# One-hots, indices and copies of a streaming stage on ScalarE instead of VectorE

## What was changed

ScalarE makes every one-hot, in two steps: Abs(place - iota) for each tile into a new buffer, and then one Relu(1 - distance) over the quad or the triple. It also makes the gather indices and copies the slots' two extra columns into the tables for later stages. Two biases that VectorE added are now added by TensorE as a matmul of a row of ones with the bias row, and ScalarE copies the results out of PSUM. VectorE keeps the additions, which are interleaved in another order (low half, slot, high half), the counts and the norms; it loads all of a quad's slot block numbers at once. The buffers of one-hots stay at two and three, the leads at three and two quads and two groups.

```diff
+        dist = sc.sb("dist", [P, QUAD, P])
+        slot_dist = sc.sb("slot_dist", [P, TRIPLE, P])
+        ones = sc.sb("ones", [P, P])
...
-        idx_set, gathered, hot_set, summed, sum_added = (sc.sem_each(n, SLOTS) for n in (
-            "idx_set", "gathered", "hot_set", "summed", "sum_added"))
-        slots_in = sc.sem_each("slots_in", 2)
-        slot_hot_set, slot_summed = (sc.sem_each(n, GROUPS) for n in ("slot_hot_set", "slot_summed"))
-        slot_added = sc.sem_counted("slot_added", GROUP_TURN)
+        idx_set, gathered, dist_set, hot_set, summed, low_added, sum_added = (sc.sem_each(n, SLOTS) for n in (
+            "idx_set", "gathered", "dist_set", "hot_set", "summed", "low_added", "sum_added"))
+        slots_in, slots_kept = (sc.sem_each(n, 2) for n in ("slots_in", "slots_kept"))
+        slot_dist_set, slot_hot_set, slot_summed = (sc.sem_each(n, GROUPS) for n in (
+            "slot_dist_set", "slot_hot_set", "slot_summed"))
+        slot_added = sc.sem_each("slot_added", GROUP_TURN)
...
+                wait(sp, slots_kept[h], it.before(d))
...
-                    ins = pe.matmul(mid_ps[:, 0, :], turned[:, i, :], w_first[:, i, :], start=(i == 0), stop=(i == 2))
-                ins.then_inc(first_made, 1)
+                    pe.matmul(mid_ps[:, 0, :], turned[:, i, :], w_first[:, i, :], start=(i == 0), stop=False)
+                pe.matmul(mid_ps[:, 0, :], ones[0:1, :], b_all[0:1, :], start=False, stop=True).then_inc(first_made, 1)
...
-                pe.matmul(qkv_ps[:], normed_t[:], w_qkv[:], start=True, stop=True).then_inc(qkv_made, 1)
+                pe.matmul(qkv_ps[:], normed_t[:], w_qkv[:], start=True, stop=False)
+                pe.matmul(qkv_ps[:], ones[0:1, :], b_qkv[0:1], start=False, stop=True).then_inc(qkv_made, 1)
...
-            act.wait_ge(made, n_made)
+            def index(it, d, k):
+                wait(act, gathered[k], it.before(d, 16 * QUAD))
+                act.activation(gat_idx[:, k, :], sh.src_cols[:, quad_tiles(it, d, k)], ACT.Copy).then_inc(idx_set[k], 1)
+
+            def spread(it, d, k):
+
+                wait(act, *freed(hot_set, k, 1, it, d))
+                for u in range(QUAD):
+                    ins = act.activation(dist[:, u, :], sh.iota[:], ACT.Abs, scale=-1.0,
+                                         bias=sh.rel_cols[:, quad_tile(it, d, k, u)])
+                ins.then_inc(dist_set[k], 1)
+                wait(act, dist_set[k], it.after(d))
+                wait(act, *freed(summed, k, 2, it, d))
+                act.activation(hot[:, k % 2], dist[:], ACT.Relu, scale=-1.0, bias=ones[:, 0:1]).then_inc(hot_set[k], 1)
+
+            def slot_spread(it, d, g):
+
+                h, first = g // per_half, g % per_half * TRIPLE
+                wait(act, slots_in[h], it.after(d, 16))
+                wait(act, *freed(slot_hot_set, g, 1, it, d))
+                for u in range(TRIPLE):
+                    ins = act.activation(slot_dist[:, u, :], sh.iota[:], ACT.Abs, scale=-1.0,
+                                         bias=slots[:, h, first + u, D + 1:D + 2])
+                ins.then_inc(slot_dist_set[g], 1)
+                wait(act, slot_dist_set[g], it.after(d))
+                wait(act, *freed(slot_summed, g, 3, it, d))
+                act.activation(slot_hot[:, g % 3], slot_dist[:], ACT.Relu, scale=-1.0, bias=ones[:, 0:1])\
+                    .then_inc(slot_hot_set[g], 1)
+
+            def keep(it, h):
+                at = slot_tiles(it, 0, h)
+                wait(act, slots_in[h], it.after(0, 16))
+                act.activation(sh.slot_low[:, at], slots[:, h, :, D + 1], ACT.Copy)
+                act.activation(sh.slot_edge[:, at], slots[:, h, :, D + 2], ACT.Relu).then_inc(slots_kept[h], 1)
...
+            def first_out(it, d):
+                wait(act, first_made, it.after(d))
+                wait(act, y_set[0], it.before(d))
+                act.activation(first[:], mid_ps[:, 0, :], ACT.Copy).then_inc(first_set[0].sem, 1)
...
+            def qkv_copy(it, d):
+                wait(act, qkv_made, it.after(d))
+                wait(act, q_stored, it.before(d, 16))
+                wait(act, kv_stored, it.before(d, 48))
+                act.activation(qkv_out[:], qkv_ps[:], ACT.Copy).then_inc(qkv_set, 1)
...
             def turns(it, slot_work, more, bp, sums):
-                if bp:
-                    at_block(bp, lambda it, d: norm2.roots(act, eps, it, d), -2)
-                    at_block(bp, means)
-                    at_block(bp, lambda it, d: norm1.roots(act, eps, it, d), -1)
-                    at_block(bp, turned_out)
-                    at_block(bp, normed_out, -2)
-            run_sum_blocks(act, turns, dict(), counts=(-3, -2, -1, 1))
+                last = isinstance(it.q, int) and it.q == TURNS - 1
+                for k in range(SLOTS):
+                    if sums:
+                        go_ahead(it, last, k, index, 3)
+                        go_ahead(it, last, k, spread, 2)
+                    if slot_work:
+                        for g in GROUPS_AT[k]:
+                            d, gg = (g + 2) // GROUPS, (g + 2) % GROUPS
+                            if more or not d:
+                                slot_spread(it, d, gg)
+                    if slot_work and k % 2:
+                        keep(it, k // 2)
+                    if bp and k == 0:
+                        at_block(bp, lambda it, d: norm2.roots(act, eps, it, d), -2)
+                        at_block(bp, first_out, -1)
+                        at_block(bp, qkv_copy, -3)
+                    if bp and k == 1:
+                        at_block(bp, means)
+                    if bp and k == 2:
+                        at_block(bp, lambda it, d: norm1.roots(act, eps, it, d), -1)
+                    if bp and k == 3:
+                        at_block(bp, turned_out)
+                        at_block(bp, normed_out, -2)
+            act.wait_ge(ready, 3)
+            start_ahead(act, index, 3)
+            start_ahead(act, spread, 2)
+            for g in range(2):
+                slot_spread(Pass(act, 0), 0, g)
+            act.wait_ge(made, n_made)
+            run_sum_blocks(act, turns, dict(dmas=(0, 1, 2), several=((16 * QUAD, 0), (16 * QUAD, 1))),
+                           counts=(-3, -2, -1, 1), dmas=(-3,), several=((48, -3),))
...
-            def index(it, d, k):
-                wait(dve, gathered[k], it.before(d, 16 * QUAD))
-                dve.tensor_scalar(gat_idx[:, k, :], sh.src_cols[:, quad_tiles(it, d, k)], 0.0, None, ALU.max)\
-                    .then_inc(idx_set[k], 1)
-
-            def spread(it, d, k):
-                wait(dve, *freed(summed, k, 2, it, d))
-                dve.tensor_tensor(hot[:, k % 2], sh.iota[:, None, :].to_broadcast([P, QUAD, P]),
-                                  sh.rel_cols[:, quad_tiles(it, d, k), None].to_broadcast([P, QUAD, P]),
-                                  ALU.is_equal).then_inc(hot_set[k], 1)
-
-            def add(it, k, low, high):
+            dve.memset(ones[:], 1.0).then_inc(ready, 1)
+
+            def add_low(it, k, low):
                 wait(dve, summed[k], it.after())
+                wait(dve, *freed(low_added, k, 1, it))
+                to = in_sum[0:HALF, bass.ds(low, 1), :].rearrange("p o c -> p (o c)")
+                dve.tensor_tensor(to, to, sum_ps[k % 2][0:HALF, 0:ROW], ALU.add).then_inc(low_added[k], 1)
+
+            def add_high(it, k, high):
                 wait(dve, *freed(sum_added, k, 1, it))
-                to = in_sum[0:HALF, bass.ds(low, 1), :].rearrange("p o c -> p (o c)")
-                dve.tensor_tensor(to, to, sum_ps[k % 2][0:HALF, 0:ROW], ALU.add)
                 to = in_sum[HALF:P, bass.ds(high, 1), :].rearrange("p o c -> p (o c)")
                 dve.tensor_tensor(to, to, sum_ps[k % 2][HALF:P, 0:ROW], ALU.add).then_inc(sum_added[k], 1)
-            def slot_spread(it, d, g):
-                h, u = g // per_half, g % per_half * TRIPLE
-                if g % per_half == 0:
-                    wait(dve, slots_in[h], it.after(d, 16))
-                    at = slot_tiles(it, d, h)
-                    dve.tensor_scalar(sh.slot_low[:, at], slots[:, h, :, D + 1], 0.0, None, ALU.add)
-                    dve.tensor_scalar(sh.slot_edge[:, at], slots[:, h, :, D + 2], 0.0, None, ALU.max)
-                wait(dve, *freed(slot_summed, g, 3, it, d))
-                dve.tensor_tensor(slot_hot[:, g % 3], sh.iota[:, None, :].to_broadcast([P, TRIPLE, P]),
-                                  slots[:, h, u:u + TRIPLE, D + 1:D + 2].to_broadcast([P, TRIPLE, P]),
-                                  ALU.is_equal).then_inc(slot_hot_set[g], 1)
-
-            def slot_add(it, g, blocks):
+            def slot_add(it, g, u, block):
                 wait(dve, slot_summed[g], it.after())
-                for u in range(TRIPLE):
-                    wait(dve, *freed(slot_added, g * TRIPLE + u, 1, it))
```

(75 more changed lines are left out.)

## What the kernel has to compute

```python
def _L0_gnn_ref(x, edge_index, W_s2d, b_s2d, W_d2s, b_d2s, W_self, b_self):
    ...
    agg_s2d = _mean_aggregate(x[src], dst, n)
    agg_d2s = _mean_aggregate(x[dst], src, n)
    out = x @ W_self + b_self + (1.0 - ALPHA) * (agg_s2d @ W_s2d + b_s2d) + ALPHA * (agg_d2s @ W_d2s + b_d2s)
...
x = _layernorm(x + _L0_gnn_ref(x, edge_index, ...), axis=-1)
...
    x_norm = _layernorm(x, g1, be1)
    q = (x_norm @ Wq + bq).reshape(num_nodes, NH, HD)
    k = (x_norm @ Wk + bk).reshape(num_nodes, NH, HD)
    v = (x_norm @ Wv + bv).reshape(num_nodes, NH, HD)
```

## The kernel as it stood

| what | value |
| --- | --- |
| time, median of 3 runs | 9343.24 us (9332.7 to 9353.0) |
| the profiled execution's own time | 9342.85 us |
| its span | 9340.9 us |
| VectorE busy | 5638.4 us (60%), 18812 instructions |
| ScalarE busy | 1053.0 us (11%), 3242 instructions |
| GpSimd busy | 6628.3 us (71%), 6743 instructions |
| TensorE matmul busy | 5667.7 us (61%), 27549 instructions |
| first and last gather of the streaming stage start at | 2315.7 and 4903.0 us |

### One profiled run, no edit

The page is one execution under the profiler, slowest core; times in us unless marked ns, Lnnn a source line. Parts: engine busy times, 40 slices in busy tenths (PEclk is TensorE's granted clock), DMA queues, the critical chain, the costliest instruction groups (busy, mean ns, idle before and its releaser), DMA issues. The chain is left out here.

```text
span 9340.9 us, 135926 instructions
## 1 busy us (share of the span) xinstructions
PE 5667.7 (61%) x27549; PEld 4912.5 (53%) x27550; DVE 5638.4 (60%) x18812; ACT 1053.0 (11%) x3242; POOL 6628.3 (71%) x6743
## 2 busy tenths in 40 slices
PE   4877777776656655556555556555554455555555
PEld 3766766775555555555543444444443454455454
DVE  6555555555766666666655776776775455555554
ACT  0111111111000000000001111111110011111111
POOL 3777777777766666666666777777776777777776
PEclk9667666665777777777767877777875556665565
DMA  7444454454443433444335666666663222222222
GB/s 187 132 132 132 132 133 131 133 132 116 107 107 105 108 105 106 107 107 107 106 87 135 157 157 159 156 157 158 157 156 92 55 58 58 58 58 58 58 58 50
DMA packets 1179153, 1052.50 MB, mean 113 GB/s; under 512 B 293987, under 2 KB 1016119, under 8 KB 1178311
## 3 DMA queue, kind: packets, MB, share of 16 engines
q1 hardware_dynamic: 963031, 601.02, 25.3%
q0 software_dynamic: 216064, 450.86, 18.5%
HBM read 762.42 MB, written 288.84 MB: 113 GB/s over the span
## 5 line engine op out<-in xcount | busy, mean ns | idle before, releaser
L1190 POOL DMA_INDIRECT a_xs<-x,a_gat_idx x1664 | 1676.0, 1007 | 924.7 <-DVE a_gat_idx L1306 503.6
L2150 POOL DMA_INDIRECT d_rows<-messages,d_idx x1728 | 1672.3, 968 | 549.4 <-issue 484.2
L894 POOL DMA_INDIRECT slot_tab<-p_rows,p_slot_idx x1664 | 1634.3, 982 | 521.4 <-issue 432.4
L1806 POOL DMA_INDIRECT b_qs<-q_tab,b_gat_idx x1664 | 1627.9, 978 | 512.2 <-issue 449.9
L2171 PE MATMUL d_sum_ps<-d_rows,d_hot 128*128 128x128 f32 x3456 | 786.8, 401 | 844.2 <-DMA d_rows<-messages,d_idx 738.7
L1220 PE MATMUL a_slot_ps<-a_slots,a_slot_hot 128*128 128x132 f32 x3528 | 744.7, 366 | 805.7 <-DVE a_slot_hot L1331 776.5
L1824 PE MATMUL b_kv_ps<-b_win,b_hot_t 128*128 128x256 f32 x3328 | 1118.6, 506 | 179.8 <-DVE b_hot_t L1937 169.2
L2171 PEld LDWEIGHTS d_sum_ps<-d_rows,d_hot 128*128 128x128 f32 x3456 | 692.8, 298 | 926.9 <-issue 489.5
L1220 PEld LDWEIGHTS a_slot_ps<-a_slots,a_slot_hot 128*128 128x128 f32 x3528 | 649.9, 267 | 876.6 <-DVE a_slot_hot L1331 443.7
L2276 DVE TENSOR_TENSOR s_work<-s_work,d_sum_ps 128x128 f32 x1728 | 496.4, 287 | 1001.3 <-PE d_sum_ps L2171 770.9
L1824 PEld LDWEIGHTS b_kv_ps<-b_win,b_hot_t 128*128 128x128 f32 x3328 | 854.7, 265 | 389.2 <-DVE b_hot_t L1937 186.7
(11 more groups left out here) (234 smaller groups left out, 8196.7 us busy)
## 6 DMA issues: line engine op xcount, KB each, us to landing
a_slots<-slot_tab SPq DMA_DIRECT2D x196, 594.0 KB
p_attr_t<-edge_attr SPq DMA_DIRECT2D x416, 256.0 KB, 2.8
messages<-b_message SPq DMA_DIRECT2D x416, 256.0 KB, 2.5
p_rel<-rel_rows SPq DMA_DIRECT2D x416, 128.0 KB
b_rel<-rel_rows SPq DMA_DIRECT2D x416, 128.0 KB, 4.0
b_win<-kv_win SPq DMA_DIRECT2D x416, 128.0 KB, 3.9
d_rows<-messages,d_idx POOLq DMA_INDIRECT x1728
slot_tab<-p_rows,p_slot_idx POOLq DMA_INDIRECT x1664
```

Of the source, the lines that this page charges most:

```text
L894: pool.indirect_dma_start(sh.slot_tab, bass.IndirectOffsetOnAxis(ap=slot_idx[:, k, u:u + 1], axis=0), rows[:, k, u, :], None).then_inc(sca ...
L1190: pool.indirect_dma_start(xs[:, k, u, 0:D], None, x, bass.IndirectOffsetOnAxis(ap=gat_idx[:, k, u:u + 1], axis=0)).then_inc(gathered[k], 16)
L1806: pool.indirect_dma_start(qs[:, k % 4, u, :], None, sh.q_tab, bass.IndirectOffsetOnAxis(ap=gat_idx[:, k % 4, u:u + 1], axis=0)).then_inc(g ...
L2150: pool.indirect_dma_start(rows[:, k, u, :], None, sh.messages, bass.IndirectOffsetOnAxis(ap=idx[:, k, u:u + 1], axis=0)).then_inc(gathered ...
```

## Expected

ScalarE, working in order, was to set the pace: 21 us of work plus 3 us of waits make 24 us a turn, 1.6 us less, over 98 turns 155 us, so about 9185 us, range 8990 to 9400.

## Measured

The kernel now needs 2.0% more time.

The changed kernel takes 9533.38 us (9527.45 to 9536.58) against 9342.47 us: ratio 1.0203, with an interval of 1.0186 to 1.0221. It is slower by 2%.

The account below looks back on a forecast made before the run.

Parts of the forecast that it names:

- Who sets the pace: Streaming stage: VectorE sets 25.6 us a turn, falls to some 18, below GpSimd (floor near 20); ScalarE then sets the pace.
- ScalarE's own work: ScalarE a turn: 9.6 us Abs, 5 us Relu, 3 us draining, 3.5 us indices, copies and node work: 21 us.
- 3 us of draining between the two steps: On ScalarE, between the Abs and the Relu of the one-hots: 3 us a turn, within the 21 us.
- ScalarE's waits: Relu of a quad's one-hots waits for TensorE to finish the quad two before, mainly twice a turn: 3 us added.
- The case that the prediction named as the strongest against itself: Abs cost more than 0.28 us, ScalarE's waits grow to 5 us: turn 27 us, kernel 9480 us; slower 0.26.
- The sum: TensorE's work before ScalarE's Relu: six slot matmuls, node matmuls, eight sum matmuls of about 0.4 us each; some 4 us.

## Review

### Why the prediction was wrong

The forecast was 9185 us, a gain of 155 us; the change cost 191 us (9342.47 to 9533.38 us).

**Who sets the pace: right for VectorE, half right for ScalarE.** It was said that VectorE sets the pace before, that taking the one-hots away puts it below GpSimd, and that ScalarE, in order, becomes the one that counts. VectorE's busy time did fall, from 16.8 to 9.5 us a turn. But ScalarE was busy only 19.6 us of a turn of 27.0 us: what counted was ScalarE's work together with its waits for TensorE.

**ScalarE's own work, estimated at 21 us a turn: right in sum, and that by luck.** A turn of 27.0 us less 6.9 us of waits for TensorE's sums is 20.0 us. The forecast was 9.6 us of distances (Abs), 5 us of Relu, 3.5 us of other pieces and 3 us of draining between the two steps. Each piece was larger: 10.9, 6.6 and 4.4 us, taken group by group. But no 3 us of draining show: the groups overlap by 2.3 us, and the idle time that is left beside the waits is 0.4 us a turn. The errors cancelled. A distance of 128 x 128 took 387 to 389 ns by itself, and four in a row 1.27 us. The Trainium skill, ScalarE: Activation LUTs, section What ACT_TABLE_LOAD costs, gives about 280 ns + 0.833 ns an element with a per-partition bias, and an overlap of about 93 ns back to back; an estimate from these figures is 387 ns for 128 elements and 1.27 us for four. The trace agrees with both.

**ScalarE's waits, put at 3 us a turn: the step that failed.** The mechanism and the places were right: the Relu into the quads' one-hots waits for the sums of two quads before, mostly at two places of the turn. The size was not: it waited 6.9 us, and that is the main cause of the outcome. At each of the two places the forecast set some 4 us of TensorE's work against 2.5 us of ScalarE's. In the turn read from the trace TensorE took 6.4 us at the first place, where the new bias matmuls stand, and 4.3 us at the second, against 2.0 us of ScalarE's each time, so the waits were 4.5 and 2.4 us. The case that the prediction named as the strongest against itself had the turn of 27 us, but with 5 us of waits and dearer distances; that its turn agrees with the 27.0 us measured is in part luck.

ScalarE and TensorE stand in a ring: ScalarE waits for sums that stand behind slot matmuls, and TensorE waits (8.4 us a turn) for slot one-hots that stand behind ScalarE's wait. With four buffers for the quads' one-hots instead of two, nothing else altered, ScalarE's wait for the sums was gone, a turn took 21.6 us (the granted clock rose with it, from 0.65 to 0.77), and the kernel 9033.97 us against 9533.38 us: 3.4% faster than the kernel before where the change was 2% slower.

**Why the wait was twice its estimate: the biases and the clock.** The sum counted a slot group, node matmuls and eight sum matmuls, and gave the two bias matmuls that the change adds no price at all. They stand exactly inside the longest wait. With them left out, which is the kernel that the sum had counted, a turn took 24.5 us where 24 were forecast, with 4.5 us of waits, and the kernel 9297.26 us. And the granted clock was taken as it was: in the steady part of the stage it fell from 0.74 to 0.65 of full speed, and TensorE's busy time rose from 15.2 to 18.5 us a turn. With the same two matmuls over 128 rows instead of one, it was 15.7 us a turn, clock 0.79, 4.9 us of waits, and the kernel 9336.34 us, level with the one before.

Two buffers by themselves did not eat the gain. With both biases back on VectorE, and ScalarE so rid of two copies as well, the ring stood as it was, the clock was 0.82, the wait 3.4 us a turn, and the kernel took 9157.8 us, 2.2% less than the one before; the forecast gain was 1.7%. From there to the changed kernel, by the ratios to the kernel before: ScalarE's two copies in place of VectorE's additions cost 1.6%, bias matmuls of 128 rows another 0.4%, and their one-row form 2.2%. The last step alone turned a kernel level with the one before into a slower one.

**The order of the two streams: not the cure by itself.** The change makes a quad's one-hots ahead of the slots' on ScalarE where VectorE had made them behind. Putting the slots first took the wait for the sums from 6.9 to 0.3 us a turn, but the kernel still took 9463.78 us, since 5.9 us came up in which ScalarE waited for the load of the next slots. That load waits for ScalarE's own copies, which the change had put late. With the copies early as well it was 9172.95 us. The prediction had no term for this load.

What stays open: why the clock fell so far (the form of the matmuls, or where the pauses lie that the ring makes), so that of the 2.2% (2.1 us a turn) only the part at equal clock, 0.67 us of TensorE at the full one and 1.1 us at the lower, is shown to be the one-row form's own; and why the gathers of the last stage, which the diff does not touch, take some 30 us longer.

### What to carry to other kernels

Before work moves to an engine that is idle, write down for each of its waits what the producer has to do between the last thing that this engine gives it and the thing that it wants back; where each must wait for the other within one turn, their times add, however idle both look. The test is cheap: more buffers for the disputed tile, here four instead of two, worth some 5% of the whole kernel. And price each small instruction that lands inside such a wait by what it does to the wait, not by its own busy time: 1.6 us a turn of bias matmuls cost 2.5 us.

### What the hardware showed that was not expected

A matmul with one row of weights and one row of data was no cheaper here than one with 128 rows, and it was worse. At the full clock TensorE took from the first layer to the sums 1.39 us without biases, 2.26 us with bias matmuls of 128 rows and 2.93 us with one-row ones; at the lower of the two clock levels (1.2 GHz) 2.56 us (3549.00 to 3551.56 in the kernel without biases), 4.26 us (3871.91 to 3876.17 in the one with 128 rows) and 5.39 us (3512.72 to 3518.11 in the one with four buffers and one-row biases). So two small additions came to 2.8 us there. Ahead of the q, k, v bias and again ahead of the sums behind it, the one-row form in the changed kernel left the weight load idle for 37.6 us in 66 turns each, up to 1.1 us at a time, put down to issue; with 128 rows there were 9.7 and 5.6 us in 72 turns.

The Trainium skill, TensorE: Matmul & The Clock Gate, section Step-by-step: what each phase is for, says that a weight load is pulled ahead of running matmuls when the row groups do not conflict or when it goes to the background weight buffer, and that its time does not depend on the rows. The trace agrees with the second: the median load for the q, k, v bias took 184 ns with one row and 190 ns with 128. That the idle gaps around the one-row matmuls come from loads that were not pulled ahead fits the first statement but is not shown: no run here tells which of its two conditions failed.

GpSimd's gathers in this stage became shorter by the move: 1016 ns on average in the stretch before, 943 to 945 ns in the changed kernel and in all six others. No run shows the cause.
